# Attention of a graph layer: probabilities turned by the DMA queue instead of the matrix engine

## What was changed

In the second layer alone:

- The transposes on TensorE, the copies out of PSUM behind them, and the row of inverse masses (GpSimd's diagonal, TensorE's product, ScalarE's copy, VectorE's multiplication) go. ScalarE now writes the high part of the probabilities, scaled by the inverse mass, as bf16 `parts` with tiles padded from 125 to 128; VectorE writes the low part. SyncE's queue turns each half by a DMA transpose of 128 x 1280 bf16, two a step, within SBUF.
- Weighted values are made for one tile of 125 columns instead of two of 250: 30 matmuls a step instead of 15. They go to one bank (two in the last head) and ScalarE copies them out.
- Scores alternate between banks 0 to 2 and 3 to 5. Weighted values lag three steps.
- Pieces 0 and 1 of the next head's projection (both of the queries) are made at steps 5 and 8, pieces 2 to 4 at the head's end, piece 5 behind the next head's first scores.

```diff
-        pt_h = place("turned_probabilities_high", [128, 2, TILES, 250], BF16)
-        pt_l = place("turned_probabilities_low", [128, 2, TILES, 250], BF16)
+        pt = place("turned_probability_parts", [128, 2, 2 * TILES, 128], BF16)
+        parts = packer(nc, WORK_AT + TILES * DIM * 4)("probability_parts", [128, 2, 2 * TILES, 128], BF16)
+        PROJECTIONS = ((0, 0), (0, 1), (1, 0), (1, 1), (1, 2), (0, 2))
+        def score_bank(h, i):
+
+            return 3 * ((h + i) % 2)
...
 # SyncE
+                for h in range(HEADS1):
+                    for i in range(TILES):
+                        T = 40 * b + 10 * h + i
+                        sp.wait_ge(part_high, T + 1)
+                        if T >= 2:
+                            sp.wait_ge(pv_done, T - 1)
+                        sp.dma_start_transpose(pt[:, T % 2, 0:TILES], parts[:, T % 2, 0:TILES].rearrange("p d n -> p (d n)")).then_inc(high_turned[T % 2], 16)
+                        sp.wait_ge(part_low, T + 1)
+                        sp.dma_start_transpose(pt[:, T % 2, TILES:], parts[:, T % 2, TILES:].rearrange("p d n -> p (d n)")).then_inc(low_turned[T % 2], 16)
...
 # TensorE
+                def weighted(h, i):
+
+                    T = 40 * b + 10 * h + i
+                    pe.wait_ge(high_turned[T % 2], 16 * (T // 2 + 1))
+                    pe.wait_ge(low_turned[T % 2], 16 * (T // 2 + 1))
...
+                    for d in range(TILES):
+                        mm = three(pe, bank(weighted_bank(h, i))[:, 0:TILE], [p[0:TILE, d, h * HDIM1:(h + 1) * HDIM1] for p in (v_h, v_l)],
+                                   [pt[0:TILE, T % 2, k * TILES + d, 0:TILE] for k in range(2)], d == 0, d == TILES - 1)
+                    mm.then_inc(pv_done, 1)
...
                 for h in range(HEADS1):
-                    more = h < HEADS1 - 1
-                    for i in range(TILES + 2):
-                        if i < TILES:
-                            scores(h, i)
+                    for i in range(TILES):
+                        scores(h, i)
+                        if i >= LAG:
+                            weighted(h, i - LAG)
+                        if h < HEADS1 - 1 and i in (5, 8):
+                            project(b, h + 1, (int(i == 8),))
                         if i == 0 and h > 0:
+                            weighted(h - 1, TILES - 2)
+                            project(b, h, (5,))
                             weighted(h - 1, TILES - 1)
...
+                    if h < HEADS1 - 1:
+                        project(b, h + 1, (2, 3, 4))
+                        weighted(h, TILES - 3)
...
 # ScalarE
+                    for i in range(TILES):
+                        if i >= 1:
+                            high_part(h, i - 1)
+                        exponentials(h, i)
+                        if i >= LAG:
+                            attend(h, i - LAG)
...
 # VectorE
+                def low_part(h, i):
+
+                    T = 40 * b + 10 * h + i
+                    dve.wait_ge(part_high, T + 1)
+                    if T >= 2:
+
+                        dve.wait_ge(low_turned[T % 2], 16 * (T // 2))
+                    dve.scalar_tensor_tensor(parts[0:TILE, T % 2, TILES:2 * TILES, 0:TILE], by_tile(prob[0:TILE, T % 2, :]),
+                                             fx.mass[0:TILE, i, 2:3], parts[0:TILE, T % 2, 0:TILES, 0:TILE],
+                                             ALU.mult, ALU.subtract).then_inc(part_low, 1)
...
+                    for i in range(TILES):
                         T = 40 * b + 10 * h + i
+                        if i >= 1:
+                            row_mass(dve, i - 1, T - 1)
+                        wait_apart(dve, fx, qk_done, T + 1)
+                        if T >= 2:
+                            dve.wait_ge(part_low, T - 1)
+                        at = BANK * score_bank(h, i)
+                        row_scores(dve, psum[0:TILE, at:at + NODES], i, T, HDIM1 ** -0.5)
...
+                        if i >= 1:
+                            low_part(h, i - 1)
```

More of the change, by code:

```diff
@@ L755, in second_layer @@
         exped = sem("exped")
-        mass_own = sem("mass_own")
         inverted = sem("inverted")
[L758 to L763, removed]
+        parts_clear = sem("probability_parts_clear")
+        part_high = sem("probability_high")
+        part_low = sem("probability_low")
+        high_turned = [sem(f"high_turned_{k}") for k in range(2)]
+        low_turned = [sem(f"low_turned_{k}") for k in range(2)]
         pv_done = sem("pv_done")
@@ L808, in kept_rows, with projection_bank, weighted_bank, by_tile @@
             return early[0:TILE, t, :] if t < EARLY else fx.nodes[0:TILE, t, :]
[L810 to L814, removed]
+        def score_bank(h, i):
+            return 3 * ((h + i) % 2)
+        def projection_bank(h, c):
+            if h == 0:
+                return (3, 7)[c % 2]
+            return 7 if c in (0, 1, 5) else score_bank(h, 1) + c - 2
+        def weighted_bank(h, i):
+            return 6 + i % 2 if h == HEADS1 - 1 else 6
+        def by_tile(rows):
+            return rows.rearrange("p (d n) -> p d n", n=TILE)
         def row_scores(dve, scores, i, T, scale):
-            p = fx.peak[0:TILE, i % 2]
-            dve.tensor_tensor_reduce(prob[0:TILE, i % 2, :], scores, fx.count_src[0:TILE, i, 0:NODES], scale, MASKED,
+            p = fx.peak[0:TILE, T % 2]
+            dve.tensor_tensor_reduce(prob[0:TILE, T % 2, :], scores, fx.count_src[0:TILE, i, 0:NODES], scale, MASKED,
                                      ALU.add, ALU.max, p[:, 0:1]).then_inc(scored, 1)
@@ L872, in block_inputs @@
                     weight(b, i, rows_of(wv, b, i))
-                for i in (0, 1):
-                    weight(b, 4 + i, head_of((wq, wk)[i], b, 0))
+                for i in range(4):
+                    weight(b, 4 + i, head_of((wq, wk)[i % 2], b, i // 2))
                 for t0, t1_ in SPILLS:
@@ L884, in _ @@
             for b in range(LAYERS1):
[L885 to L893, removed]
-                kept = spill[b].rearrange("(t p) d -> p t d", p=TILE)
-                for a, z in ROW_PARTS:
-                    sp.dma_start(early[a:z], kept[a:z, 0:EARLY]).then_inc(x_early, 16)
+                kept = spill[b].rearrange("(t p) d -> p t d", p=TILE)
+                for h in range(HEADS1):
[7 more added lines that the diff above has]
+                        sp.dma_start_transpose(pt[:, T % 2, TILES:], parts[:, T % 2, TILES:].rearrange("p d n -> p (d n)")).then_inc(low_turned[T % 2], 16)
+                        if h < HEADS1 - 2 and i in (5, 8):
+                            k = 8 + 2 * h + (i == 8)
+                            weight(b, k, head_of((wq, wk)[k % 2], b, h + 2))
+                        if h == HEADS1 - 2 and i in (5, 8):
+                            weight(b, 12 + (i == 8), rows_of(wo, b, int(i == 8)))
+                        if h == 0 and i == 2:
+                            condition(b, ((s2, sb2), (t2, tb2)), 1)
+                        if h == HEADS1 - 1 and i == 3:
+                            sp.wait_ge(proj_prod, 24 * b + 24)
+                            sp.wait_ge(x_spilled, 96 * b + 96)
+                            for a, z in ROW_PARTS:
+                                sp.dma_start(early[a:z], kept[a:z, 0:EARLY]).then_inc(x_early, 16)
                 sp.wait_ge(qk_done, 40 * b + 40)
@@ L957, in _ @@
                 pool.wait_ge(fx.counts_kept[k], 8 * GROUPS0)
-            pool.memset(raw[:, :, :], 0.0).then_inc(w_ready, 1)
-            pool.memset(mass_diag[0:1, 0, 0:1], 0.0).then_inc(w_ready, 1)
+            for k in range(2):
+                pool.memset(raw[:, k, :], 0.0).then_inc(w_ready, 1)
             pool.wait_ge(w_ready, 2)
@@ L1032, in _ @@
                 between(b - 1)
[L1033 to L1046, removed]
+                pool.wait_ge(v_low, 10 * b + 10)
+                pool.memset(parts[96:128], 0.0).then_inc(parts_clear, 1)
+                pool.wait_ge(parts_clear, 2 * b + 1)
+                pool.memset(parts[:, :, :, TILE:128], 0.0).then_inc(parts_clear, 1)
+                for h in range(HEADS1 - 1):
+                    if h == 0:
+                        pool.wait_ge(parts_clear, 2 * b + 2)
                     if h == 1:
                         pool.wait_ge(mod_ready, 20 * b + 10)
-                        pool.wait_ge(diagonal, 40 * b + 20)
+                        pool.wait_ge(w_ready, 24 * b + 2 + 8)
                         condition(b, 1)
+                    for k in range(2):
+                        i = 6 + 2 * h + k
+                        pool.wait_ge(proj_prod, 24 * b + 6 * h + 6)
+                        split(b, i, hw[:, 0, i % 2], hw[:, 1, i % 2])
             between(LAYERS1 - 1)
@@ L1134, in project @@
                 for c in chunks:
-                    w, (a, z) = c % 2, PROJ_CUTS[c // 2]
+                    w, cut = PROJECTIONS[c]
+                    a, z = PROJ_CUTS[cut]
                     if c == 0:
@@ L1138, in project @@
```

(104 more changed lines are left out.)

138 lines of the change are left out of this document (34 added, 104 removed).

## The computation

```python
def _sparse_attention(x, src, dst, wq, bq, wk, bk, wv, bv, wo, bo):
    q = (x @ wq + bq).reshape(N, H, Dh) * Dh ** (-0.5)
    k = (x @ wk + bk).reshape(N, H, Dh)
    v = (x @ wv + bv).reshape(N, H, Dh)
    scores = jnp.einsum('ehd,ehd->eh', q[src], k[dst])
    smax = jax.ops.segment_max(scores, src, num_segments=N)
    ex = jnp.exp(scores - smax[src])
    denom = jax.ops.segment_sum(ex, src, num_segments=N)
    attn = ex / denom[src]
    out = jax.ops.segment_sum(attn[:, :, None] * v[dst], src, num_segments=N)
    return out.reshape(N, D) @ wo + bo

for i in range(NUM_BLOCKS):
    y = _cond_layer_norm(x, cond, s1_w[i], s1_b[i], b1_w[i], b1_b[i])
    x = x + _sparse_attention(y, src, dst, wq[i], bq[i], ...)
    y = _cond_layer_norm(x, cond, s2_w[i], s2_b[i], b2_w[i], b2_b[i])
    x = x + jax.nn.relu(y @ m_w1[i] + m_b1[i]) @ m_w2[i] + m_b2[i]
```

## Where the time went without the edit

| what | value |
|---|---|
| median time | 2586.9 us |
| profiled execution, time / span | 2590.64 / 2588.9 us |
| mean granted TensorE clock | 0.955 of full speed |
| TensorE matmuls / weight loads busy | 2296.3 us (89%) / 1759.7 us (68%) |
| VectorE / ScalarE / GpSimd busy | 1642.1 / 1015.4 / 726.8 us |
| 898.89 to 945.50 us, inside one head: TensorE busy | 46.25 of 46.61 us |
| the same stretch: VectorE / ScalarE busy | 27.64 / 22.00 us |
| mask operation of one head's first tile, and of the next head's | starts at 883.1 and 946.09 us |

### Its profile

How to read it: one execution, slowest core, us unless ns; L and a number is a source line. 1 busy time by engine, 2 the same in 40 slices (tenths; PEclk the granted TensorE clock), 3 DMA queues, 4 the chain that set the end, 5 groups by cost and what they waited for, 6 DMA issues and landing times. The chain is left out here.

```text
span 2588.9 us, 38081 instructions
## 1 busy us (share of the span) xinstructions
PE 2296.3 (89%) x13966; PEld 1759.7 (68%) x13966; DVE 1642.1 (63%) x3546; ACT 1015.4 (39%) x1758; POOL 726.8 (28%) x627
## 2 busy tenths in 40 slices
PE   6889979999899999899999899999994996887884
PEld 5885458888777888777888787888873554333331
DVE  8996165666654666664666765566762525699974
ACT  1113134545444455434555543554540023044433
POOL 0000042121543121543121444221250000177763
PEclk9999989999999999999999999999997997998987
DMA  1011320000220000211000212000113500000001
GB/s 65 32 42 33 97 79 9 9 9 21 61 70 18 13 9 21 65 54 34 9 9 25 65 26 62 9 9 9 51 62 129 123 10 20 1 0 1 0 0 40
DMA packets 68309, 90.81 MB, mean 35 GB/s; under 512 B 21237, under 2 KB 37621, under 8 KB 68129
## 3 DMA queue, kind: packets, MB, share of 16 engines
q1 hardware_dynamic: 68129, 88.41, 11.5%
HBM read 62.94 MB, written 25.45 MB: 34 GB/s over the span
## 5 line engine op out<-in xcount | busy, mean ns | idle before, releaser
L1040 POOL TENSOR_SCALAR inverse_mass_diagonal<-identity,row_masses 125x125 f32<-125x125 f32 x160 | 96.5, 603 | 789.5 <-DVE row_masses L831 630.5
L1363 ACT ACTIVATE urned_probabilities_high<-psum 125x500 bf16<-125x500 f32 (+1 forms) x480 | 214.3, 521 | 248.9 <-PE psum L1208 248.9
L819 DVE CUSTOM_DVE_ANT_0 probabilities<-psum,counts 125x1250 f32<-125x1250 f32 x160 | 233.4, 1459 | 104.7 <-PE psum L669 69.0
L1525 DVE TENSOR_TENSOR turned_probabilities_low<-psum,urned_probabilities_high 125x500 bf16<-125x500 f32 (+1 forms) x480 | 253.3, 584 | 72.3 <-ACT urned_probabilities_high L1363 71.7
L1865 POOL TENSOR_TENSOR logs_and_shifts<-logs_by_source,target_shifts_spread 125x1250 f32<-125x1250 f32 x80 | 208.0, 2617 | 128.8 <-ACT target_shifts_spread L1998 69.4
L1366 ACT ACTIVATE probabilities<-probabilities,row_peaks 125x1250 f32<-125x1250 f32 x160 | 215.8, 1348 | 56.4 <-DVE row_peaks L823 55.2
L667 PE MATMUL psum<-urned_probabilities_high,values_high 125*128 125x250 bf16 x800 | 217.6, 272 | 10.7 <-DVE attended_turned L1487 6.5
L2104 PE MATMUL psum<-probabilities_turned,values_and_ones 125*65 125x512 f32 (+1 forms) x480 | 199.0, 561 | 21.8 <-ACT probabilities_turned L2015 11.4
L669 PE MATMUL psum<-urned_probabilities_high,values_low 125*128 125x250 bf16 x800 | 215.0, 269 | 0.0
L668 PE MATMUL psum<-turned_probabilities_low,values_high 125*128 125x250 bf16 x800 | 214.7, 268 | 0.0
L667 PE MATMUL psum<-keys_high,queries_high 128*125 128x512 f32 (+1 forms) x480 | 184.2, 384 | 25.5 <-DVE row_peaks L819 19.9
(11 more groups left out here) (281 smaller groups left out, 5349.7 us busy)
## 6 DMA issues: line engine op xcount, KB each, us to landing
weight_stage<-in_L_gnn_m_w SPq DMA_DIRECT2D x32, 256.0 KB, 2.6
block_inputs_kept<-nodes SPq DMA_DIRECT2D x8, 896.0 KB
counts_kept<-counts_by_target_rows SPq DMA_DIRECT2D x10, 625.0 KB, 3.5
counts_by_target<-counts_kept SPq DMA_DIRECT2D x1, 6103.5 KB
logs_kept<-counts SPq DMA_DIRECT2D x1, 5468.8 KB
nodes<-block_inputs_kept SPq DMA_DIRECT2D x12, 448.0 KB
logs_by_source<-logs_kept SPq DMA_DIRECT2D x1, 4375.0 KB
weight_stage<-in_L_gnn_wv SPq DMA_DIRECT2D x16, 256.0 KB, 2.6
```

What stands on the lines that cost most here:

```text
L819: dve.tensor_tensor_reduce(prob[0:TILE, i % 2, :], scores, fx.count_src[0:TILE, i, 0:NODES], scale, MASKED, ALU.add, ALU.max, p[:, 0:1]).t ...
L1363: nc.scalar.activation(dst, src, ACT.Copy).then_inc(pt_high, 1)
L1525: dve.tensor_tensor(dst, src, high, ALU.subtract).then_inc(pt_low, 1)
```

## Timing with the edit

Change in run time: -2.5%.

The changed kernel takes 2527.03 us (median of 5 runs, 2516.15 to 2532.62) against 2588.72 us before (2585.49 to 2598.14): ratio 0.9753, 95% interval 0.973 to 0.9777, 62 us less. The profiled execution of the changed kernel took 2516.15 us with a span of 2514.4 us, 74.5 us under the span before; it was the quickest of the five, so the trace shows more than the 62 us of the medians. The forecast was 2490 us, range 2420 to 2650. One run behind the experiments, of the kernel with matrix work put back, fell into a slow state (3768.74 us at a granted clock of 0.572) and stands in none of the medians.

The account below looks back on a forecast made before the run. TensorE's step was to fall from 4.62 to 3.7 us, with the mask-exponential-mass chain of 3.8 to 4.0 us then nearly setting the pace: about 4.0 us a step, about 100 us less over 160 steps, 2490 us, range 2420 to 2650.

Parts of the forecast that it names:

- TensorE paces the kernel: Inside an attention head TensorE is busy 46.25 of 46.61 us; the change takes 1.24 us a step off it.
- The price of the narrow matmuls: Weighted values on TensorE: 30 narrow matmuls instead of 15 wide, 62 ns apiece, so 1.60 us a step becomes about 1.9.
- The chain of mask, exponential and mass: Mask operation, exponential and inverse mass follow each other from tile to tile, an estimated 3.8 to 4.0 us a step.
- 0.6 us less in each of 160 steps, about 100 us: Attention steps go from 4.62 to about 4.0 us, 0.6 less, about 100 us over 160 steps.
- The projection's move lets the early pieces fill TensorE's gaps: Early pieces of the next head's projection go into TensorE's gaps; three stay in a row at head's end; no size given.
- The transposes stay hidden if a pair takes under 4 us: Two DMA transposes of 320 KB a step on one queue cost no time if a pair takes under 4 us.
- The feared other side: DMA queue: a transpose pair takes about 6 us, every step waits, 1.4 us more a step, about 2810 us; slower 0.30.
- Refilling the pipeline: At the change of heads, refilling the pipeline of three steps costs a little; no size given.

## Afterwards

### Why the prediction was partly right

**TensorE paces the kernel: right, and the main cause of the gain.** The forecast took 1.24 us of TensorE work off each of 160 steps. In an ordinary head TensorE's busy time fell from 61.58 to 50.42 us and the head from 63.0 to 54.9 us. With 1.2 us of matmuls of no other use put back into every step of the changed kernel, such a head had 61.37 us of TensorE work again and lasted 62.7 us, and the kernel took 2629.7 us instead of 2527.0: the transposes moved off TensorE are what made it faster. With that work back and all else of the change in place the kernel is slower than before the change (2588.7 us).

**The price of the narrow matmuls: 62 ns forecast, 55 ns measured.** The weighted values take 1.65 us a tile, not 1.9 (ten groups of three, 0.165 us apart).

**The chain of mask, exponential and mass: 3.8 to 4.0 us a step forecast, 3.50 measured.** The shortest steps follow each other at 3.50 us, in which VectorE does 1.46 (mask and peak), 1.52 (low part) and the small operations without a pause. TensorE has 1.78 + 1.65 = 3.43 us of work in the same step. So both engines are nearly full, and a piece of projection put into a step is not free: the step behind tile 5, with 2.8 us of it, took 6.26 us.

**"0.6 us less in each of 160 steps, about 100 us": the step that failed.** The saving was taken as equal in all heads, which makes 72 us in the twelve heads that another follows and 24 us in the four last heads of the blocks. The twelve saved 8.5 us each, 102.5 us in all, and the rest of the kernel gave 28 us back, nearly all of it the last heads and what follows them. The two errors have opposite signs; that the total stayed within the forecast's range owes something to luck. Three things are seen in one last head, which starts at 962.93 us in the changed kernel's trace and at 1009.12 us in the trace before:
- VectorE had no room in three of its steps already, since it also makes the low parts of three heads' results there, 1.45 us each: over these three steps it was busy 14.16 of 14.37 us before and 14.01 of 14.22 us after. Taking work off TensorE (13.69 us busy before, 10.84 after) didn't shorten them: 4.74 us each, where before had 4.68 to 5.00.
- The first step took 7.20 us instead of 3.67: a weighted product of the head before and the sixth projection piece, which stood ahead of the first scores, now come behind them. The head before gained by that.
- The step between tiles 7 and 8 took 8.59 us instead of 5.90, because the 1 MB of residual rows is loaded through the same queue ahead of the transposes. With the load moved behind the transposes that step took 3.81 us, but then the output weights, queued behind the rows, came late (ScalarE waited 9.6 us for them instead of 3.4), the stretch after the head grew by 4.6 us and the kernel took 2526.4 us, no less: a delay that was moved, not saved.

Why the stretches behind the last heads grew by about 2 us each in the changed kernel was not looked into.

**"The projection's move lets the early pieces fill TensorE's gaps": a gain, but hardly by filling gaps, and not sized.** With both query pieces back at the head's end the kernel took 2549.7 us: the place of the pieces is 23 us of the 62, and TensorE's relief with the new banks the other 40 or so. The two steps with a piece take 6.3 and 5.9 us, and mostly 3.5 to 3.7 us without it, so most of a piece's 2.8 us lengthens its step. The gain is at the head's end: with all pieces there its last interval takes 17.4 to 19.4 us, with two of them moved 12.0. (With the head's last weighted product ahead of the last pieces, too, the kernel took 2566.2 us: the next head's first scores then waited 1.3 us in each head for the last keys.)

**"The transposes stay hidden if a pair takes under 4 us": nearly right for the ordinary heads, less so for the kernel.** A transpose of one half lands 3.6 us after its issue. A third buffer for the turned halves gave 2516.4 us, with a ratio to the time before whose interval (0.9699 to 0.9741) overlaps the changed kernel's (0.973 to 0.9777). With the low half's transposes left out altogether the kernel took 2498.2 us, 29 us less, but its ordinary heads were hardly shorter (54.0 against 54.8 us on the average). In the profiled executions 7 us of the 29 are found, the slowest of that kernel's runs against the quickest of the changed kernel's; where the rest lies stays open. That transposes vary in how fast they land, from execution to execution, would fit, and was not shown. The feared other side, 6 us a pair and 2810 us, did not come.

**Refilling the pipeline: named, not priced.** At the start of a head TensorE makes the scores of tiles 1 to 3 and then stands still for 3.3 us until the first weighted product can start. The product waits for the low half of its tile, issued 3.65 us before. The step behind took 4.91 us instead of 3.50. With one transpose a tile instead of two TensorE stood still for 3.4 us all the same, one product later: there it waited for ScalarE to copy the first product out of the single bank, which comes behind the exponential of the fourth tile. TensorE runs ahead of VectorE's 3.50 us a tile and has to wait for it, in whichever form. After the pause nearly all 30 matmuls of the product ran at 105 ns instead of 55, at a granted clock of 0.50 (from 867.00 to 869.50 us), and the product took 2.96 us instead of 1.62: 1.3 us more. The Trainium skill, "TensorE: Matmul & The Clock Gate", section "What's actually happening", has the clock of an idle TensorE at half, 1.2 GHz; the trace agrees, with 0.50 behind a pause of 3.3 us.

### What to carry to other kernels

Moving work off the engine that paces a loop is worth its time only where no second engine is nearly full: read each kind of iteration by itself, not the average one (here VectorE had no pause in three steps of each block's last head before the change already). After such a move the next limit stands close by, here 3.50 us of VectorE against 3.43 us of TensorE, and work that is put into the loop then to "fill gaps" costs most of its length. A bulk load in a DMA queue that has become part of the inner loop delays the loop (one step of 8.59 us instead of 3.81); but moving it out helps only if neither the data that it brings nor any that is queued behind it is needed right after the loop.

### What was not expected of the hardware

A DMA transpose of 128 x 1280 bf16 (320 KB) within SBUF takes 1.34 us of the queue to issue (median of the high halves; 1.46 for the low ones) and lands 3.6 us after the start of its issue; a plain load of 256 KB lands after 2.6 us. The packets of this kernel went from 68309 to 488150, nearly all new ones under 512 B. A pair of transposes a tile kept the 16 DMA engines 82% busy at 154 GB/s, from 864 to 876 us. From these, an estimate: a pair of 2 x 327,680 B at full share (154 / 0.82 = 188 GB/s) takes 3.5 us, as long as the step. From 875.00 to 878.34 us, in which the packets of two transposes were moved, the trace has 196 GB/s:

```profile
875.00:878.34 3.34, 3.34 (x40) 3.05 (x39) 3.05 (x7) 2.59 (x5) 0.00 (x0) 1.00 1.03 196
```

The Trainium skill, "Advanced Engine Details and Errata", section "X-Bar Transpose (TRN2)", expects 350 to 400 GB/s of such transposes; here they moved about half of that, and the measurement decides. The most that the transposes' packets reach in any stretch of 2 us is 285 GB/s, from 997.75 to 999.75 us.

Transposes that were queued behind a 1 MB load took 2.3 to 2.97 us to issue, about twice as long as others.
